# Preact attention and depthwise convolution: fp16 image halves transposed by DMA instead of by TensorE

**Trace summary.** How to read it: one execution, slowest core, us unless ns; L and a number is a source line. 1 busy time by engine, 2 the same in 40 slices (tenths; PEclk the granted TensorE clock), 3 DMA queues, 4 the chain that set the end, 5 groups by cost and what they waited for, 6 DMA issues and landing times.

```text
span 510.4 us, 10690 instructions
## 1 busy us (share of the span) xinstructions
PE 480.5 (94%) x3402; PEld 418.6 (82%) x3402; DVE 435.3 (85%) x1212; ACT 305.2 (60%) x794; POOL 204.8 (40%) x113
## 2 busy tenths in 40 slices
PE   2899899999999999999999998999999999999995
PEld 2678678787877877777787787989999999999994
DVE  4987988887888788788888759699999999999995
ACT  1356256345536635644663535778888888878860
POOL 3102552463365256346426637514262433423600
PEclk9999999999999999999999999999999999999999
DMA  7732022022012202202000000135445272533445
GB/s 217 211 106 83 2 84 82 2 83 83 14 70 82 71 11 82 82 4 78 1 2 0 1 16 23 55 95 135 113 113 156 70 221 59 171 111 113 116 120 149
DMA packets 52933, 41.95 MB, mean 82 GB/s; under 512 B 12146, under 2 KB 46654, under 8 KB 52894
## 3 DMA queue, kind: packets, MB, share of 16 engines
q1 hardware_dynamic: 52908, 41.63, 28.2%
HBM read 24.69 MB, written 17.05 MB: 82 GB/s over the span
## 4 chain that ended last, share of the span: by engine, by line
PE 52%; POOL 16%; ACT 13%; DVE 9%; issue 6%; DMA 2%; SPq 1%; POOLq 1%; DVEq 0%; ACTq 0%
PE bank L1057 11%; PE bank L1059 10%; PE bank L1058 10%; POOL band L427 6%; POOL band L418 6%; PE bank L962 6%; ACT band L498 5%; PE bank L945 3%; PE bank L1020 3%; ACT yT L498 2%; PE bank L894 2%; ACT yT L529 2%; POOL columns_room L412 2%; PE bank L986 2%; PE bank L907 2%
## 5 line engine op out<-in xcount | busy, mean ns | idle before, releaser
L511 ACT ACTIVATE band<-bank,edge 128x192 f32<-128x192 f32 x488 | 153.7, 530 | 32.4 <-PE bank L1059 25.7
L471 POOL TENSOR_TENSOR yT<-yT,soft_room 128x2048 f32 (+3 forms) x20 | 66.8, 3346 | 102.0 <-DMA soft_room<-shift_rows 100.6
L1057 PE MATMUL bank<-yT,band 128*128 (+1 forms) x512 | 104.0, 285 | 0.8 <-DVE nt_room L866 0.8
L1059 PE MATMUL bank<-yT,band 128*128 (+1 forms) x512 | 99.0, 275 | 0.0
L427 POOL TENSOR_TENSOR band<-yT 128x2048 f32 (+1 forms) x14 | 50.4, 3600 | 113.0 <-ACT yT L529 113.0
L1058 PE MATMUL bank<-yT,band 128*128 (+1 forms) x512 | 95.6, 268 | 0.0
L962 PE MATMUL bank<-nt_room,band 128*128 128x256 f32 x352 | 83.0, 380 | 0.5 <-ACT yT L529 0.5
L868 DVE TENSOR_TENSOR yT<-yT,weights 128x512 f32 x64 | 81.9, 1280 | 0.0
L1057 PEld LDWEIGHTS bank<-yT,band 128*128 128x128 f32 x512 | 77.5, 191 | 2.5 <-issue 1.2
L1058 PEld LDWEIGHTS bank<-yT,band 128*128 128x128 f32 x512 | 77.8, 192 | 0.0
L1059 PEld LDWEIGHTS bank<-yT,band 128*128 128x128 f32 x512 | 77.7, 192 | 0.0
(11 more groups left out here) (113 smaller groups left out, 692.6 us busy)
## 6 DMA issues: line engine op xcount, KB each, us to landing
out<-yT SPq DMA_DIRECT2D x15, 1024.0 KB, 5.8
yT<-in_x SPq DMA_DIRECT2D x10, 1024.0 KB, 5.5
band<-in_x SPq DMA_DIRECT2D x5, 1024.0 KB, 5.5
weights<-table_rows SPq DMA_DIRECT2D x16, 256.0 KB, 3.4
soft_room<-shift_rows SPq DMA_DIRECT2D x16, 128.0 KB, 6.0
band<-in_x SPq DMA_DIRECT2D x2, 512.0 KB, 4.4
out<-yT SPq DMA_DIRECT2D x2, 512.0 KB, 3.8
taps<-book_wide SPq DMA_DIRECT2D x12, 24.5 KB
```

Source lines behind the costliest of these rows:

```text
L471: return pool.tensor_tensor(own, own, shifts[:, u, chans, images].rearrange("p c b -> p b c").unsqueeze(3) .to_broadcast([P, images.stop - ...
L511: ins = nc.scalar.activation(dst, src, ACT.Copy, scale=keep)
L1057: T.matmul(dst[:, c, :, :], band[:, par, CB + ch, :], src, start=True, stop=False)
L1059: ins = T.matmul(dst[:, c, :, 0:HG - 1], band[:, par, ch, :], src[:, :, 1:HG], start=False, stop=True)
```

**Timings so far.**

| | before |
|---|---|
| time, median of 3 | 512.75 us (511.85 to 513.18) |
| profiled execution, own time / span | 512.23 us / 510.4 us |
| PE busy | 480.5 us (94%) |
| PEld busy | 418.6 us (82%) |
| DVE busy | 435.3 us (85%) |
| ACT busy | 305.2 us (60%) |
| POOL busy | 204.8 us (40%) |
| granted TensorE clock | 0.998 |
| DMA rate, first three slices of 12.8 us | 217, 211, 106 GB/s |
| load of one image, 1024 KB | 5.5 us from issue to landing |

**Computes.**

```python
# x: (16, 256, 32, 32) float32
x = x + attention(_gn(x), W_qkv, b_qkv, W_proj, b_proj)
x = x + depthwise_conv7x7(_gn(x), codebook[IDX] * SIGNS) + bias

def attention(v):                       # 8 heads of 32 channels, hw = 1024
    p = einsum('oc,bchw->bohw', W_qkv, v) + b_qkv
    ph = p.reshape(b, 8, 32, hw)        # q = k = v = ph
    att = softmax(einsum('bhdn,bhen->bhde', ph, ph) * hw ** -0.5)
    out = einsum('bhde,bhen->bhdn', att, ph).reshape(b, c, h, w)
    return einsum('oc,bchw->bohw', W_proj, out) + b_proj
```

**Patch.** The float32 image is normalised in place in one of four buffers. It is split into its fp16 halves in the channel layout (`xs`, two buffers) by ScalarE and VectorE, two operations of 1024 columns each per image and engine, and two transposing DMAs per image, issued by SyncE, write `xcT`. Normalising and splitting run two steps ahead. The Gram matrix of image i+1 moves from the head of step i+1 into step i, its first half in front of BT and its second in front of N, and has PSUM banks of its own. VectorE's order changes with it.

```diff
-        xraw = [halves(carve(CH * N)), halves(slab(B - 3, CH * N)), halves(slab(B - 2, CH * N))]
-        xc = [halves(carve(CH * N)), halves(carve(CH * N)), halves(slab(B - 1, CH * N))]
+        xc = [halves(slab(B - 3, CH * N)), halves(slab(B - 2, CH * N)), halves(slab(B - 1, CH * N)), halves(carve(CH * N))]
+        xs = [t.bitcast(F16).rearrange("p (h k t q) -> p h k t q", h=CH, k=HG, t=2) for t in split_rooms]
 # SyncE
             load(1, 1)
             load(2, 2)
+            load(3, 3)
...
             def load_later(i, turn):
-                sp.wait_ge(x_normed, (i - 2) * CH)
+                sp.wait_ge(x1_done[1], (i - 3) * 2)
                 load(i, turn)
+            def turn_round(i, parity, h):
+                sp.wait_ge(lo_out, i * CH + h + 1)
+                if h == 0 and not only(i, 0):
+                    sp.wait_ge(gram_done, i * CH)
+                sp.dma_start_transpose(xcT[:, :, :, h * P:(h + 1) * P].rearrange("p k t c -> p (k t) c"),
+                                       xs[parity][:, h, :, :, :].rearrange("p k t q -> p (k t q)")).then_inc(xT_loaded, 16)
+            def step(i, turn):
+                turn_round(i + 1, (turn + 1) % 2, 1)
+                if not only(i, 0, B - 3, B - 2):
+                    load_later(i + 3, (turn + 3) % XBUFS)
+                if not only(i, B - 2):
+                    turn_round(i + 2, turn % 2, 0)
+            turn_round(0, 0, 0)
+            turn_round(0, 0, 1)
+            turn_round(1, 1, 0)
 # ScalarE
+            def split_hi(i, turn, h):
+                act.wait_ge(x_normed, i * CH + h + 1)
+                nc.scalar.activation(xs[turn % 2][:, h, :, 0, :], xc[turn][:, h, :].rearrange("p (k q) -> p k q", q=P),
+                                     ACT.Copy, scale=SPLIT).then_inc(hi_out, 1)
...
                 copy_out(2)
                 copy_out(3)
+                if more:
+                    copy_z(i + 1, 0)
+                if further:
+                    normalise(i + 2, far, 0)
                 act.wait_ge(bt_done, i + 1)
                 nc.scalar.activation(bt_sb, GB[:, :].rearrange("p (h c) -> p h c", h=CH), ACT.Copy).then_inc(bt_out, 1)
+                if further:
+                    split_hi(i + 2, far, 0)
                 if more:
-                    split_hi(i + 1, 2)
-                    split_hi(i + 1, 3)
+                    copy_z(i + 1, 1)
+                if further:
+                    normalise(i + 2, far, 1)
+                    split_hi(i + 2, far, 1)
 # VectorE, order of a step afterwards
+                small_sum, wcol, w_rows
+                split_lo(i + 1, nxt, 1)
+                bias
+                sums = image_sums(far, QUARTERS)
+                sum_squares(i - 2)
+                S + bias, transpose, add, max, nmax
+                group_stats(i + 2, sums)
+                reciprocal, att scaled
+                mean_parts(i + 1); image_norm(i + 2, far)
+                half_gram(i + 1, 0)
+                weigh rows of image i
+                split_lo(i + 2, far, 0)
+                half_gram(i + 1, 1)
+                nT of image i
 # TensorE
-                gram_half(0)
-                gram_half(1)
-                x1(0)
                 U
-                x1(1, range(0, 1))
+                x1(0)
                 S
-                x1(1, range(1, 2))
-                x1(2)
-                x1(3, range(0, 1))
+                for j in range(1, 4):
+                    x1(j)
                 if more:
-                    transposes(i + 1, nxt, 0)
-                    transposes(i + 1, nxt, 1)
-                x1(3, range(1, 2))
+                    gram_half(i + 1, 0)
                 BT
                 if more:
-                    transposes(i + 1, nxt, 2)
-                    transposes(i + 1, nxt, 3)
+                    gram_half(i + 1, 1)
                 N
```

More of the change, by code:

```diff
@@ L66 @@
 PERM_ROWS = 16
+XBUFS = 4
 CB = 16
@@ L151, in halves @@
             return a.rearrange("p (h n) -> p h n", h=CH)
-        xraw = [halves(carve(CH * N)), halves(slab(B - 3, CH * N)), halves(slab(B - 2, CH * N))]
+        split_rooms = [carve(CH * N)]
         xcT = carve(HG * C).bitcast(F16).rearrange("p (k t c) -> p k t c", k=HG, t=2)
@@ L157, in build @@
         flipped = carve(CH * C)[:, 0:CH * P]
-        xc = [halves(carve(CH * N)), halves(carve(CH * N)), halves(slab(B - 1, CH * N))]
+        xc = [halves(slab(B - 3, CH * N)), halves(slab(B - 2, CH * N)), halves(slab(B - 1, CH * N)), halves(carve(CH * N))]
+        split_rooms.append(carve(CH * N))
+        xs = [t.bitcast(F16).rearrange("p (h k t q) -> p h k t q", h=CH, k=HG, t=2) for t in split_rooms]
         sq = carve(CH * N).rearrange("p (c h) -> p c h", h=HG)
-        sq_last = xc[1].rearrange("p h n -> p (h n)").rearrange("p (c h) -> p c h", h=HG)
+        sq_last = split_rooms[1].rearrange("p (c h) -> p c h", h=HG)
         weights = sb("weights", [P, 12 * C])
@@ L194, in build @@
         rstd, nbias, mu, rest, rest2, mu0, w0 = (column() for _ in range(7))
-        sd = column(3 * CH).rearrange("p (t h) -> p t h", t=3)
+        sd = column(XBUFS * CH).rearrange("p (t h) -> p t h", t=XBUFS)
         mu_parts = column(2 * CH).bitcast(BF16).rearrange("p (h q) -> p h q", q=4)
@@ L210, in build @@
         bank = [ctx.enter_context(nc.psum_tensor(f"bank{i}", [P, 512], F32)) for i in range(8)]
-        TIN = [bank[0], bank[1]]
+        GRAM = [bank[0], bank[1]]
         GB, UX, SN = bank[2], bank[3], bank[4]
-        GRAM = [GB, UX]
         X1 = [bank[5], bank[6]]
@@ L230, in only @@
             return isinstance(i, int) and i in steps_apart
-        def transposed(i, n):
-            return X1[n % 2] if only(i, 0) and n >= 2 else TIN[n % 2]
         SPREAD = bank[0:4]
@@ L240, in build @@
         consts_loaded = sem("consts_loaded")
-        x_loaded, x_normed = [sem(f"x{i}_loaded") for i in range(3)], sem("x_normed")
+        x_loaded, x_normed = [sem(f"x{i}_loaded") for i in range(XBUFS)], sem("x_normed")
         first_loaded = [sem(f"first{h}_loaded") for h in range(CH)]
@@ L250, in build @@
         aw_ready, aw_kept, beta_ready = sem("aw_ready"), sem("aw_kept"), sem("beta_ready")
-        xT_done, hi_out, lo_out = sem("xT_done"), sem("hi_out"), sem("lo_out")
+        xT_loaded, hi_out, lo_out = sem("xT_loaded"), sem("hi_out"), sem("lo_out")
         gram_done, hl_out, z_out = sem("gram_done"), sem("hl_out"), sem("z_out")
@@ L278, in steps, with loads_until @@
         def steps(eng, step):
[L283 to L289, removed]
+            for i in range(XBUFS):
+                step(i, 0, i)
+            with eng.Fori(1, B // XBUFS - 1) as it:
+                for u in range(XBUFS):
+                    step(it * XBUFS + u, it, u)
+            for i in range(B - XBUFS, B + 1):
+                step(i, i // XBUFS, i % XBUFS)
+        def loads_until(cycle, turn, ahead):
+            n = cycle + (turn + ahead) // XBUFS
+            return n if (turn + ahead) % XBUFS == 0 else n + 1
         def block_of(t, k):
@@ L306, in load @@
             def load(i, turn):
-                sp.dma_start(xraw[turn], x_v[:, :, i, :]).then_inc(x_loaded[turn], 16)
+                sp.dma_start(xc[turn], x_v[:, :, i, :]).then_inc(x_loaded[turn], 16)
             for h in range(CH):
-                sp.dma_start(xraw[0][:, h, :], x_v[:, h, 0, :]).then_inc(first_loaded[h], 16)
+                sp.dma_start(xc[0][:, h, :], x_v[:, h, 0, :]).then_inc(first_loaded[h], 16)
             sp.dma_start(book_turns, book.rearrange("n o -> o n").to_broadcast([PERM_COPIES, BOOK])).then_inc(book_turned, 16)
@@ L328, in load_later @@
             def load_later(i, turn):
-                sp.wait_ge(x_normed, (i - 2) * CH)
+                sp.wait_ge(x1_done[1], (i - 3) * 2)
                 load(i, turn)
-            load_later(3, 0)
+            def turn_round(i, parity, h):
[13 more added lines that the diff above has]
+            turn_round(1, 1, 0)
+            step(0, 0)
             sp.wait_ge(book_cut, 1)
@@ L336, in _ @@
                              book_parts[:, q, :].unsqueeze(1).to_broadcast([P, COPIES, BOOK // P])).then_inc(book_stored, 16)
-            load_later(4, 1)
+            step(1, 1)
             sp.wait_ge(book_stored, PARTS * 16)
@@ L346, in _ @@
                       .then_inc(taps_gathered, 16)
[L347 to L352, removed]
+            for i in range(2, B - 1):
+                step(i, i % XBUFS)
             sp.wait_ge(s_done, B)
@@ L446, in _ @@
             power(0)
+            power(1)
             cut_book()
-            power(1)
             power(2)
+            power(3)
             square(0, first=True)
-            with pool.Fori(3, B) as i:
+            with pool.Fori(4, B) as i:
                 power(i)
-                square(i - 2)
+                square(i - 3)
+            square(B - 3)
             pool.wait_ge(x1_out, (B - 1) * 4)
@@ L494, in normalise, with copy_z @@
                     act.wait_ge(mu_ready, i + 1)
```

(228 more changed lines are left out.)

**After the run.** The kernel now needs 20.4% more time.

The changed kernel takes 618.28 us (613.0 to 619.7) where the kernel before takes 512.84 us: a ratio of 1.204, with an interval of 1.198 to 1.210. It is slower by 105 us, outside the range that was forecast and on the other side.

A forecast was written before the change was run, and what follows sets the result against it. The prediction took VectorE to take over the bound from TensorE, at about 16.5 us a step. Steps gain 22 us and the start loses 12: 512.7 - 22 + 12 = 503 us, range 494 to 535.

The forecast's parts named there:

- VectorE keeps its work: In each step, VectorE's work stays at 15.1 us: four `lo` pieces of 0.64 us become two of twice the width.
- TensorE's 2.1 us of transposes less: In each step, taking the transposes off TensorE saves 1.09 + 1.04 = 2.1 us, from 17.53 to about 15.4 us.
- A step of 16.5 us without trouble: In the loop, VectorE holds a step at about 16.5 us instead of 18.00; fifteen steps at 1.5 us less give 22 us.
- The start, 10 us lost net: Before the loop, queued transposing DMAs delay the first U by 16 us; step 0 gets back about 6, leaving 10 lost.
- 2 us more for a low clock: At the start, the waiting TensorE may have a lower clock, costing some 2 us more.
- The transposing DMAs, named as the strongest way to slower: At 11 us each instead of 3 to 4, steps take 22 us or more, ending near 580 us; slower overall: 0.35.

**Why the prediction was wrong.**

**The main cause: VectorE stands still while GpSimd squares.** The change moves the small operations on the statistics to the end of the step, just where GpSimd squares and folds an image. There a subtraction of 128 x 2 elements takes 3.58 us, as long as the square's 3.60 us, instead of the 0.16 us that it took in the kernel before. Others are held by the folds. VectorE is busy 21 us in a step and not 15. Cutting GpSimd's squares and folds from 256 channels to 4, with every instruction and wait kept, brought the changed kernel from 618.3 to 511.2 us and VectorE to 14.96 us a step. The same cut in the kernel before gave only 2.1 us. Holding the square back until the statistics are done, with all work kept, gave 590.3 us, and the stall moved to other instructions: a sum of 128 x 2 elements behind the square's new start took 2.74 us, to the square's end. The Trainium skill, "SBUF — State Buffer", section "Who interferes with whom", has the rule: VectorE and GpSimd share a pair of ports, a VectorE instruction with two SBUF inputs or in a mode that uses both ports for one tensor takes part of it, and whoever comes first holds it for its whole instruction. The traces agree: held were operations with two SBUF operands and float32 copies and scalar operations in SBUF (2.31 and 0.62 us instead of 0.17); not held were copies from PSUM (0.28 us) and 32 x 32 transposes (0.24 us). GpSimd was held in turn: with the square held back, its second fold met a VectorE instruction of two SBUF operands that was already running, and took 1.90 us instead of 1.04.

**The step that failed: "VectorE keeps its work".** The prediction took VectorE's 15.1 us a step over from the kernel before. The work was kept, 14.96 us when measured without squares beside it; the time was not. It looked at how much each engine has to do and at VectorE's order, but not at which of its instructions would meet GpSimd's 8.7 us. It named VectorE as the engine that would hold the step, at 16.5 us. VectorE did hold it, but at 24.6 us and by its stalls, not by its work.

**What the stall set off.** `mu`, the last of the statistics, came late, ScalarE's normalise waited 7.2 us for it, and the copy of BT stood behind that. TensorE stood still 6.2 to 7.6 us, and then did N at a granted clock of 0.50, in 3.4 to 3.8 us and not 1.97. With the copy of BT moved in front of the normalise alone the kernel took 595.2 us: a step of 23.1 us, with VectorE still held. With the squares cut as well the move was worth only 2.7 us. Of the 7.4 us that a step loses between 24.6 and 17.2, VectorE's stalls are 6.0 to 6.5 us (20.97 and 21.41 less 14.96). That the remaining 0.9 to 1.4 us is N's low clock wasn't isolated.

**TensorE's 2.1 us of transposes less:** too much. With the squares cut it is busy 15.96 us a step against 17.53, which is 1.6 us less.

**A step of 16.5 us without trouble:** it was 17.2 us with the squares cut, so the gain of 1.5 us a step was sized too large even then. VectorE was taken to fill the step with its work; it is busy 14.96 us there. TensorE is idle 1.2 us a step, 1.1 of it in front of N, for the copy of BT behind ScalarE's normalise.

**The start, 10 us lost net, and 2 us more for a low clock:** the sum came out near, at 10.8 us for the second U, but by luck. The first U came 12.9 us later and not 16, and step 0 gave back 2.1 us and not 6; the two misses cancel. The low clock was there: 0.52 while TensorE did the first Gram matrix, which took 6.1 us against 3.9 us before. The loss at the start takes most of the gain of 14 steps at 1.0 us, which is why even the kernel with the squares cut only ties with the one before (ratio 0.998).

**The transposing DMAs, named as the strongest way to slower:** wrong mechanism. They took 4.3 us from issue to landing, a little over the 3 to 4 us estimated, and not 11. TensorE waited for them 9.7 us in the whole kernel, nearly all at the start. Slower came by a way that wasn't named.

**What to carry to other kernels.**

Before moving VectorE's work, write beside each instruction whether it has two operands in SBUF or is a float32 copy or scalar operation there, and look at what GpSimd does in that stretch: a 0.16 us instruction beside a 3.6 us one costs 3.6 us. A VectorE instruction on tiny data with a mean of microseconds is the sign, and it counts as busy, so the busy share hides it. Keep the statistics' small chains in stretches where GpSimd rests, and let what TensorE waits for stand ahead of what waits for VectorE in ScalarE's order.

**What was unexpected of the hardware.**

Issuing a transposing DMA of 512 KB keeps SyncE for about 1.9 us (the median of 32), against 0.4 us for a plain load of 1024 KB. From the third step on TensorE waited for none of them. One issue of each kind in the changed kernel:

```profile
72.03 1.77 SPq L342 DMA_TRANSPOSE band<-band  x1
...
83.65 0.42 SPq L310 DMA_DIRECT2D yT<-in_x  x1
```

GpSimd is slowed in turn where VectorE's two-operand instructions are long. With the square held back until the statistics were done, VectorE's `lo` half (128 x 1024) was held by the first fold and ran on beside the second, which then took 1.90 us and not 1.04. The three folds took 5.08 us together, against 4.2 us beside the small instructions.
